# Adding an attention mask on TensorE, and one VectorE operation for four maxima

**Trace summary.** How to read it: one execution, slowest core, us unless ns; L and a number is a source line. 1 busy time by engine, 2 the same in 40 slices (tenths; PEclk the granted TensorE clock), 3 DMA queues, 4 the chain that set the end, 5 groups by cost and what they waited for, 6 DMA issues and landing times.

```text
span 1081.5 us, 17178 instructions
## 1 busy us (share of the span) xinstructions
PE 871.0 (81%) x4656; PEld 582.2 (54%) x4656; DVE 767.0 (71%) x2687; ACT 556.5 (51%) x1744; POOL 408.7 (38%) x503
## 2 busy tenths in 40 slices
PE   6451299999469798888889888888888887987877
PEld 6331188888345455555555555555555555554555
DVE  3625367665457578779868878977986887876785
ACT  2622066656212266555556555655655655565761
POOL 3377643333431402613533253261344323233132
PEclk9965599999869999999999999999999999999997
DMA  9699758666220101111111120111002010110200
GB/s 260 238 354 363 265 209 290 246 237 226 80 47 1 32 10 21 41 25 19 23 37 19 24 48 13 22 34 35 18 14 47 13 28 13 21 23 8 40 9 11
DMA packets 140355, 93.66 MB, mean 87 GB/s; under 512 B 79866, under 2 KB 120292, under 8 KB 136292
## 3 DMA queue, kind: packets, MB, share of 16 engines
q1 hardware_dynamic: 135108, 82.06, 25.6%
q0 software_dynamic: 4096, 8.40, 2.6%
q10 hardware_dynamic: 1056, 2.10, 0.7%
HBM read 59.46 MB, written 33.06 MB: 86 GB/s over the span
## 4 chain that ended last, share of the span: by engine, by line
PE 41%; DVE 26%; POOL 12%; issue 10%; ACT 10%; DMA 2%; SPq 0%; DVEq 0%; ACTq 0%; POOLq 0%
POOL xs_dram L588 6%; PE U L1216 5%; ACT pr L834 5%; PE U L1220 5%; PE U L1217 5%; PE Y L1382 4%; PE M L1429 3%; DVE M L1151 3%; DVE xin L1049 3%; DVE h L1091 2%; DVE h_amax L1012 1%; DVE nmax L1151 1%; PE M L1424 1%; DVE h L1095 1%; DMA nat<-in_ctx 1%
## 5 line engine op out<-in xcount | busy, mean ns | idle before, releaser
L834 ACT ACTIVATE pr<-M,nmax 128x128 f32<-128x128 f32 x512 | 180.8, 368 | 75.6 <-DVE nmax L1151 66.6
L1151 DVE CUSTOM_DVE_ANT_0 M<-M,mneg 128x128 f32<-128x128 f32 x512 | 132.3, 319 | 17.8 <-PE M L1424 17.1
L1382 PE MATMUL Y<-h,w_f 128*128 128x512 f32 x256 | 139.6, 632 | 0.0
L839 ACT ACTIVATE pT<-M 128x512 f32<-128x512 f32 x121 | 72.6, 600 | 129.0 <-PE M L1429 128.9
L1216 PE MATMUL U<-xn_hi,w_hi 128*128 128x512 f32 x256 | 119.9, 468 | 4.0 <-DVE h L1095 2.1
L1091 DVE SCALAR_TENSOR_TENSOR h<-h,U 128x512 f32<-128x512 f32 x128 | 87.4, 683 | 35.2 <-ACT h L805 34.0
L1429 PE MATMUL M<-ident,pr 128*128 128x128 f32 x484 | 78.2, 285 | 35.9 <-ACT pr L834 24.0
L834 ACT ACTIVATION_READ_ACCUMULATOR pr<-M,nmax 128x1 f32 x512 | 105.9, 207 | 0.0
L805 ACT ACTIVATE h<-U 128x512 f32<-128x512 f32 x128 | 76.4, 597 | 56.2 <-PE U L1220 48.1
L1217 PE MATMUL U<-xn_hi,w_lo 128*128 128x512 f32 x256 | 103.3, 404 | 0.0
L1220 PE MATMUL U<-xn_lo,w_hi 128*128 128x512 f32 x256 | 103.1, 403 | 0.0
(11 more groups left out here) (373 smaller groups left out, 2027.1 us busy)
## 6 DMA issues: line engine op xcount, KB each, us to landing
wt<-w_dram SPq DMA_DIRECT2D x23, 1024.0 KB, 4.8
w_dram<-wt SPq DMA_DIRECT2D x8, 1024.0 KB, 8.7
xs_dram<-xr SPq DMA_DIRECT2D x1, 5888.0 KB, 20.8
ys_dram<-acc SPq DMA_DIRECT2D x12, 256.0 KB, 2.3
key_stack<-k_dram SPq DMA_DIRECT2D x192, 16.0 KB
wt<-k_dram SPq DMA_DIRECT2D x192, 16.0 KB
ys_dram<-part SPq DMA_DIRECT2D x11, 256.0 KB, 2.1
pr<-in_L_xattn_W SPq DMA_DIRECT2D x8, 256.0 KB, 6.4
```

What stands on the lines that cost most here:

```text
L834: done = nc.scalar.activation(pr[i % 2][:, c], bank[:, c], ACT.Exp, bias=nmax[i % 4][:, r:r + 1], scale=-1.0, accum_out=rsum[b % 2][:, HB ...
L839: nc.scalar.activation(pT[i % 2][:, :], bank[:, :], ACT.Copy).then_inc(emptied, 1)
L1151: ins = nc.vector.tensor_tensor_reduce(bank[:, c], bank[:, c], mneg[i // HB % 2][:, :], 1.0, BIG, ALU.add, ALU.min, nmax[i % 4][:, r:r + 1])
L1382: nc.tensor.matmul(Y[:, :], w2_f[:, e, cs], h32[i % 3][:, :], start=(c == 0), stop=(c == FC - 1)).then_inc(down_done, 1)
```

**Starting point.**

| | before |
|---|---|
| time, median of 3 (range) | 1086.97 us (1085.61 to 1089.36) |
| profiled execution: time, span | 1083.24 us, 1081.5 us |
| TensorE busy | 871.0 us (81%) |
| VectorE busy | 767.0 us (71%) |
| ScalarE busy | 556.5 us (51%) |
| GpSimd busy | 408.7 us (38%) |
| mean granted TensorE clock | 0.935 |

**Reference program.**

```python
q = _split_heads(query @ Wq.T + bq)
k = _split_heads(key @ Wk.T + bk)
v = _split_heads(value @ Wv.T + bv)
scores = jnp.einsum('bhqd,bhkd->bhqk', q, k) / np.sqrt(D_K)
scores = jnp.where(mask[:, None, :, :] == 0, jnp.float32(-1000000000.0), scores)
p_attn = jax.nn.softmax(scores, axis=-1)
attn = jnp.einsum('bhqk,bhkd->bhqd', p_attn, v)
```

**Change tried.**

`mneg` becomes an fp32r tile. In step `s` TensorE first multiplies the identity with `mneg`, repeated for the four heads, into the bank and then adds the scores' product to it. VectorE's four operations become one reduction that finds the four minima and writes nothing back. The waits on the mask's tile move from VectorE's `max` to TensorE's `s`.

```diff
--- before.py
+++ after.py
@@ -248,7 +248,7 @@
         kst = [v.rearrange("p (j i n) -> p j i n", j=HB, i=HB) for v in (key_stack[:, :], wt[2][:, :])]
         vst = [sb(f"vst{i}", [P, VPAD + H * CG]) for i in range(2)]
         mask_sb = [sb(f"mask_sb{i}", [P, S], int32) for i in range(2)]
-        mneg = [sb(f"mneg{i}", [P, S]) for i in range(2)]
+        mneg = [sb(f"mneg{i}", [P, S], fp32r) for i in range(2)]
         nmax = [sb(f"nmax{i}", [P, HB]) for i in range(4)]
         pr = [sb(f"pr{i}", [P, NT]) for i in range(2)]
         pT = [sb(f"pT{i}", [P, NT]) for i in range(2)]
@@ -1137,19 +1137,14 @@
 
                     dve.wait_ge(mask_loaded[i % 2], 16 * (i // 2 + 1))
                     if i >= 2:
-                        dve.wait_ge(nmax_done, (i - 1) * HB)
+                        dve.wait_ge(m_full, m_at["s", (i - 1) * HB - 1] + 1)
                     nc.vector.tensor_scalar(mneg[i % 2][:, :], mask_sb[i % 2][:, :], 0, MASKED, ALU.is_equal, ALU.mult).then_inc(mask_made, 1)
                 elif what == "max":
                     dve.wait_ge(m_full, m_at["s", i] + 1)
                     if i >= 4:
                         dve.wait_ge(*m_given_back(("s", i - 4)))
-                    if i % HB == 0:
-                        dve.wait_ge(mask_made, i // HB + 1)
                     bank = m_bank(("s", i))[0]
-                    for r in range(HB):
-                        c = slice(r * S, (r + 1) * S)
-                        ins = nc.vector.tensor_tensor_reduce(bank[:, c], bank[:, c], mneg[i // HB % 2][:, :], 1.0, BIG, ALU.add, ALU.min, nmax[i % 4][:, r:r + 1])
-                    ins.then_inc(nmax_done, 1)
+                    nc.vector.tensor_reduce(nmax[i % 4][:, :], bank[:, :].rearrange("p (r n) -> p r n", r=HB), AX.X, ALU.min).then_inc(nmax_done, 1)
                 elif what == "rs":
                     dve.wait_ge(*m_given_back(("s", HB * i + HB - 1)))
                     nc.vector.reciprocal(rinv[:, :], rsum[i % 2][:, :]).then_inc(rinv_made, 1)
@@ -1417,11 +1412,14 @@
                     b, j = i // HB, i % HB
                     g, t = b // TG, slice(b % TG * S, (b % TG + 1) * S)
                     if j == 0:
+                        pe.wait_ge(mask_made, b + 1)
+                    nc.tensor.matmul(bank[:, :], ident_r[:, :], mneg[b % 2][:, :].unsqueeze(1).broadcast_to([P, HB, S]), start=True, stop=False)
+                    if j == 0:
                         if b % TG == 0:
                             for r in range(HB):
                                 pe.wait_ge(*m_given_back(("qs", g * HB + r)))
                         pe.wait_ge(k_loaded[b % 2], 16 * 12 * (b // 2 + 1))
-                    nc.tensor.matmul(bank[:, :], qst[g % 2][:, j, t], kst[b % 2][:, j, :, :].rearrange("p i n -> p (i n)"), start=True, stop=True).then_inc(m_full, 1)
+                    nc.tensor.matmul(bank[:, :], qst[g % 2][:, j, t], kst[b % 2][:, j, :, :].rearrange("p i n -> p (i n)"), start=False, stop=True).then_inc(m_full, 1)
                 elif what == "pt":
                     pe.wait_ge(*m_given_back(("s", i)))
                     for h in range(HB):
```

**Forecast.** TensorE and VectorE, in fixed order, both lie on the chain that ended last (41%, 26%), TensorE fuller. 12 us off and 12 us on cancel, about 2 us of cost remains: 1089 us, between 1074 and 1101.

**Outcome.** New time over old: 0.9846, so faster.

The kernel with the change took 1069.65 us (median of 4, 1067.0 to 1072.97), against 1086.29 us (1084.32 to 1089.36) before: a ratio of 0.9846, 95% interval 0.9804 to 0.9887, or 16.6 us less. The forecast was 1089 us, slightly slower.

The account below looks back on a forecast made before the run.

Parts of the forecast that it names:

- by the forecast 30 us of TensorE: One added 512-column product a step on TensorE; products start 0.23 us apart, so 128 of them cost 30 us.
- 12 us gained: VectorE's four mask-and-minimum operations become one reduction: about 12 of the 37 us freed come off the path.
- 12 us lost: The 30 us of products added to TensorE put 12 us on the path, by its 41% of the chain.
- the last term: Slightly more cost than gain, about 2 us, because TensorE is the fuller engine between 450 and 1000 us.
- VectorE's saving: Four operations at 0.97 us a step become a reduction estimated at 0.68: 0.29 us a step, 37 us over 128.
- the forecast's own third: The mask's line L1151 holds about 4% of the chain, 43 of the 124 us that the 128 steps take.
- The mask's line holds a third of its own time on the chain, so about 12 of the 37 us come off: L1151, the mask-and-minimum line: 43 of its 124 us lie on the chain, so about 12 of 37 us come off.
- TensorE's 41% of the chain puts 12 us of the products' 30 on the path: TensorE holds 41% of the chain that ended last; of 30 us of added products, 12 us lengthen the path.
- TensorE is the fuller engine: Between 450 and 1000 us TensorE is 87% busy against VectorE's 81%; the added products make it 91%.
- The other outcome that the forecast named: If TensorE's 73 us of idle time are mostly VectorE's backlog, the products fit in: about 1075 us.

**Why the prediction was wrong.**

The main cause of the measured outcome: the single reduction takes 42.0 us of busy time off VectorE, and that alone brought 21.0 us, while the 128 products of the mask, by the forecast 30 us of TensorE, cost only 2.5 to 5.0 us, since much of them went into times in which TensorE waits for other engines (with the product alone these waits fell from 69.9 to 57.1 us between 450 and 1000 us). The runs that show it: with the single reduction and no product the kernel took 1064.66 us against 1085.69 us before; with the product and the four old operations it took 1088.20 us, 2.5 us more than before. The forecast set 12 us gained against 12 us lost and 2 us more of cost, which makes +2 us; measured were -16.6 us. About 9 us of the difference lie in VectorE's relief, 7 us or more in the products and 2 us in the last term.

- **VectorE's saving was mis-sized.** The prediction set 0.97 us from start to start for the four operations against an estimate of 0.68 us for the reduction, 37 us in all. The reduction's row is indeed 0.68 us long, but the next operation starts 0.60 us after it. From start to start the saving is 0.37 us a step, 47 us over 128 steps; the busy time fell by 42.0 us. By the forecast's own third these 10 us more are worth only 3 us.
- **"The mask's line holds a third of its own time on the chain, so about 12 of the 37 us come off" failed.** Scaled by the chain's third, even 47 us would give only 16. The reduction alone brought 21.0 us for 42.0 us of VectorE, a rate of 0.50. Putting 43.5 us of VectorE's busy time back behind the reduction, by a spare operation, cost 19.1 us (1088.70 against 1069.65 us), a rate of 0.44. Sending the four operations' output to SBUF instead of PSUM freed 14.8 us and brought 10 us, 0.68, with an interval that holds one half. All three lie above the third, the second least surely: some of its spare operations ran up to 1.18 us long, and from start to start they took 53.7 us in the trace, by which the rate is 0.36 (0.45 for the reduction alone, 21.0 of 47 us). So the share under one line's name in one execution was too low a price here. Why exactly was not shown. The argument is that VectorE works its list in order, so what stands behind the operation starts sooner too. That the minima come earlier is a smaller part: with them early and VectorE's time put back nothing of the gain was left.
- **"TensorE's 41% of the chain puts 12 us of the products' 30 on the path" failed as well.** The engine's share belongs to all its products, in other parts of the kernel too; at the spot where the new product went, the score product's line held about 1%. The products cost 2.5 us alone and 3.7 to 5.0 us on top of the reduction. TensorE's busy time rose by 12.2 us over the whole change and its idle time (span minus busy) fell from 210.5 to 186.8 us. A second product a step cost 7 to 9 us more: by then TensorE's waits in 450 to 1000 us had come down from 69.9 to 53.9 us, and they came down to 41.8 us with it.
- **"TensorE is the fuller engine" tipped the forecast the wrong way.** The forecast took it for the tighter engine because matmuls keep it busy for 87% of 450 to 1000 us, against VectorE's 81%. Yet TensorE had 69.9 us of waits for other engines there, and with the change they fell to 53.9 us. The Trainium skill, page "Perfetto Trace Analysis", section "Identifying the Most-Contended Engine", says to optimise the engine with the highest occupancy first, but that matmul busy time is not a good measure of how near TensorE is to its limit, and that for TensorE one should go by the matmul work done against the peak and by the busy share of the weight loads. The trace agrees: weight loads were busy for 296.2 of these 550 us, 54%, less than VectorE's 81%, and relief of VectorE brought 21.0 us, while 30 us of products fitted in for 2.5 to 5.0 us.
- **The other outcome that the forecast named was nearer, with too small a size.** It said that if TensorE's idle time is mostly VectorE's backlog, the products fit in and the kernel takes about 1075 us; 1069.65 us was measured. That the products mostly fit is shown. That the waits are mostly VectorE's is half right: 24.8 of the 69.9 us name VectorE and 12.7 us the exponentials behind its minima. The size was too small because it kept the 12 us for VectorE's relief.
- **TensorE's clock is not why the products are cheap.** Before, the granted clock fell to 0.50 of full speed, the 1.2 GHz level, in the course of 716 to 718 us, in which TensorE was busy for 0.32 of the 2 us:

```profile
716.00:718.00 2.00, 0.32 (x3) 0.07 (x2) 1.97 (x6) 1.50 (x8) 1.92 (x2) 0.82 0.00 0
718.00:720.00 2.00, 2.00 (x7) 1.81 (x8) 1.93 (x14) 0.60 (x1) 1.82 (x4) 0.50 0.28 80
```

  Four spare products in front of each step at the seams between groups brought the kernel before 6 us, with a mean granted clock of 0.944 against 0.935. But the mask's product, added to the kernel before, cost 2.5 us and left the mean granted clock as it was (0.938 against 0.937). And with the spare products at the seams both with and without the mask's products, the granted clock was 0.946 in both and the mask's products still cost only 4.5 us (1067.17 against 1062.70 us). How the 6 us divide between the clock and other effects stays open.

**What to carry to other kernels.**

Compare an operation with its replacement from start to start, not a start distance with the length of a row. Price added work by the waits at the spot where it goes, and not by its engine's share of the chain or of the span: in this schedule of fixed lists an engine that was 87% busy took 30 us of work for 2.5 to 5.0 us, and a microsecond taken off the less busy VectorE paid about half a microsecond. The room is used up as it is filled: the next 30 us cost 7 to 9 us. With one wait relieved, look for the next: moving one of TensorE's transposes, which waited for GpSimd, behind other work, with spare products at the seams, brought the kernel from 1068.73 to 1059.95 us.

**What the hardware showed.**

Where VectorE's fused add-and-minimum of 128x128 wrote to PSUM it took 329 ns, and 286 ns where it wrote to SBUF, with the same inputs; the read of its accumulator behind it took 140 and 83 ns. The Trainium skill, page "VectorE: DVE Perf Modes", section "Two Vector instructions with no wait between them", says that an operation which also writes out its accumulator is two instructions; the trace agrees, with one accumulator read for each of the 512 operations. The same page of the Trainium skill, section "Rules for kernel authors", calls `tensor_reduce` "the slowest DVE op" and advises restructuring. Here one reduction of 128x512 at 0.60 us from start to start replaced four fused operations at 0.97 us, and the reduction's row of 0.68 us is as long as that of the two-input operation of 128x512 behind it, so in this case the reduction was the cheaper form and not the slow one.

The same kind of fused operation on 128x128 with all its inputs and outputs in SBUF, as it was put back behind the reduction, took 283 ns in the median but up to 1180 ns; with one input in PSUM and the output in SBUF it took 295 ns at most. Each of the 45 rows, of 128, that are longer than 350 ns overlaps in time with an operation of GpSimd. Whether GpSimd is the cause was not tested.
